# Three attention cores: row maxima from half-height products of two heads, value products in halves, causal zeroing on GpSimd, loops unrolled

## What was changed

Four things change, in all three cores unless a mask is named. The six slots stay for the columns. For the rows, slots 0 to 3 alone are used: even heads read them at partitions 0 to 63 of the old tiles, odd heads from copies q2 and k2 at partitions 64 to 127, which eight further loads a step fill (20 loads in place of 12). The two products of a pair are issued one behind the other, then their masks. The values of the two middle key tiles (in the full core of tiles 1 to 3) go in two halves of their columns, one behind each pair of column products. In the causal core the column products get no mask; GpSimd sets the future part of each key tile's exponentials to zero instead, and the values wait for that. The loops over batches are written out.

```diff
-                wait(pe, s["mx"], 8 * x.n + 2 * t + j // 2 - 1)
-                mm = nc.tensor.matmul(s.ps[:, j, 0:W], qs[x.g][0:R, j * T + t * P:j * T + (t + 1) * P],
-                                      ks[x.g][0:R, j * T:j * T + W], start=True, stop=mask is None)
...
+                wait(pe, s["mx"], 8 * x.n + 2 * t + pair - 1)
+                nc.tensor.matmul(s.ps[:, 2 * pair, 0:W], qs[x.g][0:64, 2 * pair * T + t * P:2 * pair * T + (t + 1) * P],
+                                 ks[x.g][0:64, 2 * pair * T:2 * pair * T + W], start=True, stop=mask is None)
+                mm = nc.tensor.matmul(s.ps[:, 2 * pair + 1, 0:W], q2[x.g][64:P, pair * T + t * P:pair * T + (t + 1) * P],
+                                      k2[x.g][64:P, pair * T:pair * T + W], start=True, stop=mask is None)
+                for j in (2 * pair, 2 * pair + 1):
+                    if mask == "causal":
+                        mm = nc.tensor.matmul(s.ps[:, j, t * P:W], c.identb[:, :], c.causal[:, :], start=False, stop=True)
...
-                if mask == "causal":
-                    mm = nc.tensor.matmul(out[:, q0:q0 + P], c.causal[:, :], c.identb[:, :], start=False, stop=True)
...
+            def values(x, kt, half):
...
+                width = T - q0
+                if kt == 0 or width <= P:
+                    parts = [(q0, T), None]
+                else:
+                    parts = [(q0, q0 + width // 2), (q0 + width // 2, T)]
...
+                    pe.wait_ge(s["msk"] if mask == "causal" else s["ex"], 4 * x.n + kt + 1 if mask == "causal" else 16 * x.n + 4 * kt + 4)
...
                     for j in range(GH):
                         columns(x, kt, j)
-                        if after2 is not None:
-                            rows(after2, kt, j)
-                        if j == 1:
+                        if after2 is not None and j % 2 == 0:
+                            rows(after2, kt, j // 2)
+                        if j % 2 == 1:
                             if kt:
-                                values(x, kt - 1)
+                                values(x, kt - 1, j // 2)
                             elif before is not None:
-                                values(before, TPB - 1)
+                                values(before, TPB - 1, j // 2)
...
+                        if slot < 4:
+                            at = 64 + D * slot
+                            sp.dma_start(copy_rows((q2, k2)[q][x.g][at:at + D, :], T),
+                                         src.rearrange("(h two d) n -> two d h n", two=2, d=D)[1]).then_inc(ld[x.g], 16)
...
+            def hide_future(x, kt):
+
+                pool.wait_ge(s["ex"], 16 * x.n + 4 * kt + 4)
+                block = copy_rows(pt[kt % 2], T)[:, :, kt * P:(kt + 1) * P]
+                nc.gpsimd.affine_select(out=block, in_=block, compare_op=ALU.is_ge, fill=0.0, base=0,
+                                        pattern=[[0, GH], [1, P]], channel_multiplier=-1).then_inc(s["msk"], 1)
...
+            def run(body):
...
+            for n in range(last_n + 1):
+                body(*[Step(n + d) if 0 <= n + d <= last_n else None for d in (-1, 0, 1, 2, 3)])
```

More of the change, by code:

```diff
@@ L566, in attention_core @@
     sems = ["ld0", "ld1", "ld2", "ld3", "zero", "sel", "ks", "sc", "mx", "nmd", "mt", "mc", "rp", "vs", "st", "ex",
-            "ov", "of", "ot", "norm", "dve", "pool"]
-    bufs = [("qs", NG * GH * T, BF16), ("ks_", NG * GH * T, BF16), ("pt", 2 * GH * T, F32), ("selb", GH, BF16),
+            "ov", "of", "ot", "norm", "dve", "pool", "msk"]
+    bufs = [("qs", NG * GH * T, BF16), ("ks_", NG * GH * T, BF16), ("q2", NG * GH // 2 * T, BF16),
+            ("k2", NG * GH // 2 * T, BF16), ("pt", 2 * GH * T, F32), ("selb", GH, BF16),
             ("nmf", 2 * NT, F32), ("mtb", 2 * TPB * 32, BF16), ("mrow", 2 * T, BF16),
@@ L571, in attention_core @@
     last_n = B * NG - 1
+    LOADS = 16 * 20
     with stage(k, name, sems, bufs) as s:
@@ L575, in attention_core @@
         ks = [s["ks_"][:, i * G:(i + 1) * G] for i in range(NG)]
+        q2 = [s["q2"][:, i * G // 2:(i + 1) * G // 2] for i in range(NG)]
+        k2 = [s["k2"][:, i * G // 2:(i + 1) * G // 2] for i in range(NG)]
         pt = [s["pt"][:, i * G:(i + 1) * G] for i in range(2)]
@@ L584, in attention_core, with __init__ @@
         class Step:
[L587 to L611, removed]
+            def __init__(self, n):
+                self.n, self.b, self.g, self.par = n, n // NG, n % NG, n % 2
+        def run(body):
+            for n in range(last_n + 1):
+                body(*[Step(n + d) if 0 <= n + d <= last_n else None for d in (-1, 0, 1, 2, 3)])
         def wait(eng, sem, value):
-            if not isinstance(value, int) or value > 0:
+            if value > 0:
                 eng.wait_ge(sem, value)
@@ L627, in load @@
                         src = scratch[:, m, q, x.g * GH * D:(x.g + 1) * GH * D]
-                        src = src[x.b] if isinstance(x.b, int) else src[ds(x.b, 1)].rearrange("o r n -> (o r) n")
+                        src = src[x.b]
                         sp.dma_start(copy_rows(dst[x.g][D * slot:D * slot + D, :], T),
                                      src.rearrange("(h d) n -> d h n", d=D)).then_inc(ld[x.g], 16)
+                        if slot < 4:
+                            at = 64 + D * slot
+                            sp.dma_start(copy_rows((q2, k2)[q][x.g][at:at + D, :], T),
+                                         src.rearrange("(h two d) n -> two d h n", two=2, d=D)[1]).then_inc(ld[x.g], 16)
             for u in range(3):
-                load(Step(0, u))
+                load(Step(u))
             def body(before, x, after, after2, after3):
@@ L639, in body, with rows @@
                     load(after3)
-            run(sp, body)
+            run(body)
         @s.block.tensor
         def _(pe):
-            def rows(x, t, j):
+            def rows(x, t, pair):
                 W = (t + 1) * P if tri else T
-                if j % 2 == 0:
-                    wait(pe, s["mx"], 8 * x.n + 2 * t + j // 2 - 1)
-                mm = nc.tensor.matmul(s.ps[:, j, 0:W], qs[x.g][0:R, j * T + t * P:j * T + (t + 1) * P],
-                                      ks[x.g][0:R, j * T:j * T + W], start=True, stop=mask is None)
-                if mask == "causal":
[L653 to L661, removed]
@@ new lines, in rows @@
+                for j in (2 * pair, 2 * pair + 1):
+                    if mask == "causal":
+                        mm = nc.tensor.matmul(s.ps[:, j, t * P:W], c.identb[:, :], c.causal[:, :], start=False, stop=True)
+                    elif mask == "sparse":
+                        mm = nc.tensor.matmul(s.ps[:, j, 0:W], c.identb[:, :], maskb[:, ds(x.b * (TPB * T) + t * T, W)],
+                                              start=False, stop=t > 0)
+                        if t == 0:
+                            mm = nc.tensor.matmul(s.ps[:, j, 0:P], c.fold[:, :], c.lnm[:, 0:P], start=False, stop=True)
@@ L663, in columns @@
+                mm.then_inc(s["sc"], 1)
             def columns(x, kt, j):
@@ L669, in columns @@
                 mm = nc.tensor.matmul(out[:, q0:T], ks[x.g][:, j * T + kt * P:j * T + (kt + 1) * P],
-                                      qs[x.g][:, j * T + q0:(j + 1) * T], start=True, stop=mask is None)
-                if mask == "causal":
-                    mm = nc.tensor.matmul(out[:, q0:q0 + P], c.causal[:, :], c.identb[:, :], start=False, stop=True)
-                elif mask == "sparse":
+                                      qs[x.g][:, j * T + q0:(j + 1) * T], start=True, stop=mask != "sparse")
+                if mask == "sparse":
                     mm = nc.tensor.matmul(out[:, q0:T], c.identb[:, :],
@@ L678, in columns @@
                 mm.then_inc(s["st"], 1)
-            def values(x, kt):
+            def values(x, kt, half):
                 q0 = kt * P if tri else 0
[L683 to L687, removed]
+                width = T - q0
[3 more added lines that the diff above has]
+                    parts = [(q0, q0 + width // 2), (q0 + width // 2, T)]
+                if parts[half] is None:
+                    return
+                lo, hi = parts[half]
+                if half == 0:
+                    if kt == 0:
+                        pe.wait_ge(s["vs"], x.n + 1)
+                        wait(pe, s["of"], x.n)
+                    pe.wait_ge(s["msk"] if mask == "causal" else s["ex"], 4 * x.n + kt + 1 if mask == "causal" else 16 * x.n + 4 * kt + 4)
                 for j in range(GH):
-                    mm = nc.tensor.matmul(s.ps[32 * j:32 * j + 32, 7, q0:T],
+                    mm = nc.tensor.matmul(s.ps[32 * j:32 * j + 32, 7, lo:hi],
                                           vs[x.par][:, (kt * GH + j) * 32:(kt * GH + j + 1) * 32],
-                                          pt[kt % 2][:, j * T + q0:(j + 1) * T], start=kt == 0, stop=kt == TPB - 1)
-                mm.then_inc(s["ov"], 1)
```

(54 more changed lines are left out.)

## The program it belongs to

```python
scores = jnp.einsum('bhqd,bhkd->bhqk', q, k) / math.sqrt(Hd)   # B=4, H=16, S=512, Hd=16
scores = jnp.where(causal[None, None], -jnp.inf, scores)       # layer 3; layer 0 keeps 64 keys of each query
attn = jax.nn.softmax(scores, axis=-1)
out = jnp.einsum('bhqk,bhkd->bhqd', attn, v)
```

## Baseline

| | |
|---|---|
| median of 3 runs | 2536.72 us (2531.98 to 2538.94) |
| the profiled execution's own time, its span | 2537.3 us, 2535.4 us |
| first and last exponential: sparse core (a0a) | 237.3 and 440.7 us |
| first and last exponential: full core (a1a) | 879.9 and 1082.6 us |
| first and last exponential: causal core (a3a) | 2001.6 and 2175.2 us |
| TensorE's one wait for the first load in a0a, a1a, a3a | 10.3, 14.2, 14.3 us |
| loads from the scratch: KB each, us from issue to landing in a1a | 64.0, 2.4 |
| starts of three such loads in a row on SyncE's queue | 960.33, 960.80, 961.27 us |

### Its profile

How to read it: one execution, slowest core, us unless ns; L and a number is a source line. 1 busy time by engine, 2 the same in 40 slices (tenths; PEclk the granted TensorE clock), 3 DMA queues, 4 the chain that set the end, 5 groups by cost and what they waited for, 6 DMA issues and landing times. The chain is left out here.

```text
span 2535.4 us, 28973 instructions
## 1 busy us (share of the span) xinstructions
PE 1925.8 (76%) x9188; PEld 1080.7 (43%) x9188; DVE 1511.1 (60%) x2430; ACT 909.6 (36%) x1657; POOL 141.6 (6%) x206
## 2 busy tenths in 40 slices
PE   8666999582076699935998878848838699899794
PEld 7433554331063223223445655535624355544363
DVE  4366664535735588646885237268865577479604
ACT  1223556236512377722211222421113467532320
POOL 2000000100000000030000000000000000200101
PEclk9888999796587699977998888979978799999897
DMA  5114220000001422001000010000012322000000
GB/s 174 50 67 58 58 60 25 1 0 0 0 14 66 95 63 62 26 1 67 0 0 0 0 50 1 0 0 0 1 59 75 97 68 60 1 1 0 1 0 34
DMA packets 87087, 84.60 MB, mean 33 GB/s; under 512 B 11973, under 2 KB 82131, under 8 KB 86740
## 3 DMA queue, kind: packets, MB, share of 16 engines
q1 hardware_dynamic: 86996, 83.46, 11.5%
HBM read 62.44 MB, written 20.97 MB: 33 GB/s over the span
## 5 line engine op out<-in xcount | busy, mean ns | idle before, releaser
L756 DVE TENSOR_REDUCE a1a_nmf<-a1a_ps 128x2 f32<-128x1024 f32 x128 | 152.2, 1221 | 34.8 <-PE a1a_ps L650 32.3
L1577 PE MATMUL m_r_ps<-m_wq,m_r_xfb 128*128 128x512 f32 x384 | 170.2, 605 | 3.0 <-DVE m_r_prod L1648 3.0
L841 ACT ACTIVATE a1a_pt<-a1a_ps 128x512 f32<-128x512 f32 x256 | 139.6, 599 | 57.4 <-PE a1a_ps L669 56.5
L756 DVE TENSOR_REDUCE a0a_nmf<-a0a_ps 128x2 f32<-128x256 f32 (+3 forms) x128 | 104.9, 824 | 82.7 <-PE a0a_ps L656 65.3
L841 ACT ACTIVATE a0a_pt<-a0a_ps 128x512 f32<-128x512 f32 (+3 forms) x256 | 110.0, 438 | 86.7 <-PE a0a_ps L674 58.6
L1359 PE MATMUL f0d_ps<-f_down,f0d_ob 128*128 128x256 f32 x192 | 44.4, 396 | 123.0 <-DVE f0d_ob L1329 123.0
L756 DVE TENSOR_REDUCE a3a_nmf<-a3a_ps 128x2 f32<-128x256 f32 (+3 forms) x128 | 102.4, 822 | 57.0 <-PE a3a_ps L653 56.0
L841 ACT ACTIVATE a3a_pt<-a3a_ps 128x512 f32<-128x512 f32 (+3 forms) x256 | 106.2, 437 | 58.2 <-PE a3a_ps L672 52.4
L650 PE MATMUL a1a_ps<-a1a_ks_,a1a_qs 96*128 96x512 bf16 x256 | 102.0, 412 | 19.7 <-DMA a1a_ks_<-a_scratch 14.2
L2392 PE MATMUL i_s_ps<-i_s_xfb,i_wx 128*128 128x512 f32 x256 | 115.1, 592 | 0.0
L1577 PEld LDWEIGHTS m_r_ps<-m_wq,m_r_xfb 128*128 128x128 f32 x384 | 73.8, 194 | 96.2 <-issue 89.5
(11 more groups left out here) (554 smaller groups left out, 4239.7 us busy)
## 6 DMA issues: line engine op xcount, KB each, us to landing
a0a_qs<-a_scratch SPq DMA_DIRECT2D x96, 64.0 KB, 2.8
a0a_ks_<-a_scratch SPq DMA_DIRECT2D x96, 64.0 KB, 2.8
a1a_qs<-a_scratch SPq DMA_DIRECT2D x96, 64.0 KB, 2.4
a1a_ks_<-a_scratch SPq DMA_DIRECT2D x96, 64.0 KB, 2.4
a3a_qs<-a_scratch SPq DMA_DIRECT2D x96, 64.0 KB, 2.6
a3a_ks_<-a_scratch SPq DMA_DIRECT2D x96, 64.0 KB, 2.7
tok_x1b<-in_xT SPq DMA_DIRECT2D x2, 2048.0 KB, 9.4
m_wq<-in_m_wqkv SPq DMA_DIRECT2D x1, 3072.0 KB
```

The lines of the kernel that those rows point to most:

```text
L756: nc.vector.tensor_reduce(nm[x.par][:, GH * t + 2 * pair:GH * t + 2 * pair + 2], s.ps[:, 2 * pair:2 * pair + 2, 0:W], AX.X, ALU.max, negat ...
L841: nc.scalar.activation(pt[kt % 2][:, j * T + q0:(j + 1) * T], s.ps[:, 4 + j % 2, q0:T], ACT.Exp).then_inc(s["ex"], 1)
L1577: mm = nc.tensor.matmul(s.ps[:, 2 + 2 * q + u, :], s["xfb"][:, i * T + j * P:i * T + (j + 1) * P], wq[:, i * 3 * EH + q * EH + u * T:i * 3 ...
```

## Expected

The prediction took TensorE to set the pace in all three attention cores. Its terms were summed to near +40 us, with some visits hiding in existing waits, giving 2568 us, slower (0.60); range 2505 to 2605.

## Timing with the edit

Change in run time: +1.4%.

The changed kernel took 2572.64 us (median of 4 runs, 2568.26 to 2575.48) where the kernel before took 2534.93 us (2531.98 to 2538.94 over 4 runs): the ratio is 1.0142 with a 95% interval of 1.0126 to 1.0157, so it is slower by 1.4%, 37.7 us between the two medians. The profiled execution took 2575.3 us over a span of 2573.6 us.

What follows compares the result with a forecast made beforehand.

Steps and rivals of the forecast that it cites:

- the discount to some 31: All three cores: some shape-change visits hide in waits already there, so the forecast is 2568 us despite a sum near +40.
- step of 12.4 us for the first two cores: Sparse and full cores: a step was taken to last about 12.4 us, against 11.1 us in the causal core.
- Changing the array's shape costs about 0.2 us a visit: TensorE in the cores: going to another product shape and back costs about 0.2 us; each half-height pair was expected to pay.
- Sparse core, +12 us: Sparse core: half-height row pairs, 8 in 14 steps, add about 6 us; value halves, two visits a step, add 6.
- Full core, +9 us for the halves: Full core: value products in halves add three shape-change visits a step, +9 us; half-height rows add nothing.
- Causal core, +13 us net for the wait for the select: Causal core: TensorE sheds mask products but waits for GpSimd's select, about 1.0 us long; +0.2 us a key tile, 64 tiles.
- Longer starts, +12 us: Start of each core: first load grows from 12 to 20 transfers, about 0.47 us apart; +4 us at each of three.
- The strongest way to the other side: Half-height pairs switch for nothing, TensorE sheds some 16 us in sparse and full cores, more in causal: about 2505; faster 0.27.

## Review

### Why the prediction was right

It said 2568 us, slower; 2572.64 us was measured. The main cause: half-height row products with the loads that feed them. With these alone put back to full height the kernel took 2542.89 us, 30 us less: 7.5 us less in the sparse core and 11.5 in the causal one, nothing in the full one, and the rest ahead of the cores, where TensorE's waits for the first load fell from 13.3, 17.3 and 17.4 us to 10.1, 14.2 and 14.2.

That the total came within 5 us is in part luck. As written, the terms add up to 46 us (6, 6, 9, 13 and 12), not to the 40 it named, and the discount to some 31, for visits that hide, was not worked out. The full core then took 8.5 us less than its term, and in the causal core 13 us for the select came to nothing while 11.5 us that had no term took their place. Its step of 12.4 us for the first two cores was also read short (13.2 and 12.8 us from one of ScalarE's casts to the next), but no term uses it.

Point by point:

- **Changing the array's shape costs about 0.2 us a visit, and a half-height pair pays it.** Right. The pair starts 0.1 us late and the product behind it 0.1 us late, while the saving is one product: 0.21 us at 512 columns, 0.14 on average under a mask. With both products of a pair on the same half of the array, so that nothing ran side by side, the sparse core grew by another 15.8 us, the price of one product in each of 112 visits (0.14 us on average). This agrees with two statements of the Trainium skill: "TensorEngine Tiling (Array Packing)", section "Key Properties", says that changing the tiling mode drains TensorE; "TensorE: Matmul & The Clock Gate", section "Part 3: Packing small matmuls — row/col tiling", says that products in different row groups start about 4 ns apart, and here the starts lie at most 0.01 us apart. The price of the change, about 0.1 us each way, is the traces'.
- **Sparse core, +12 us (6 for rows, 6 for value halves).** Right: 14.8 us, 7.5 for the rows and 7.4 for the halves by the runs that undo one of them, beside rounding.
- **Full core, +9 us for the halves.** Too large: 2.0 us (203.2 with the halves, 201.2 without), and +0.5 over the kernel before in all. The weight loads of the column products there had waited 78.9 us for ScalarE with the values whole and waited 46.6 us with the halves, so most of the extra visits seem to have fallen into waits; the prediction had allowed for that in its total, not in this term.
- **Causal core, +13 us net for the wait for the select.** The total was near (9.8 us) and the cause wrong. TensorE does wait 13.0 us for the select in all, but the mask products that it no longer does were worth as much: with the mask put back on TensorE the time from first to last exponential is 182.8 us against 183.4, and select and halves together, on top of loops written out, leave it at 171.9. The term was a gross wait counted as net. The select took 637 ns, not 1.0 us. What really cost there is what the sum had left out: the half-height visits, 6.6 us, which it priced for the sparse and full cores only, and the twenty loads a step, 4.9 us. The two were parted by loading the copies in the first batch only (178.5 us, between 183.4 and the 171.9 of full-height rows). The loads cost because twenty issues at 0.47 us and a landing of 2.1 us make 11.5 us, longer than the 11.0 us of a causal step with full-height rows and twelve loads. Writing the loops out took back 1.7 us: 6.6 + 4.9 - 1.7 = 9.8.
- **Longer starts, +12 us, by eight more issues at 0.47 us.** Right in size, 11.6 us (4.3, 1.6 and 5.7), and mostly in the reason. In the causal core the first product starts 2.7 us after the twentieth issue, where it started 2.9 us after the twelfth, and TensorE's wait for the first load grew by 3.0 to 3.1 us in each core. The sum did not have that TensorE then waits another 2.1, 1.1 and 3.1 us for the second step's loads. For twelve loads closer issues alone do not help: with these issued from two queues in 2.8 us the first product came no sooner, because the bytes arrived at the same 130 GB/s. The twenty loads on one queue moved 102 GB/s over the first 12 us.
- **Writing out the loops** was not in the sum. Alone it made the kernel faster by 0.3% (2529.18 us).

The strongest way to the other side needed half-height pairs that switch for nothing. They don't. A version that keeps each part only where it pays (half-height pairs in the full core alone, directly ahead of the value products; the select in the causal core with a third buffer and an extra pair of columns to work in; the sparse core as before; loops written out; the first loads on two queues, which gained nothing) took 2515.51 us, 0.8% less than the kernel before.

### What to carry to other kernels

A product packed beside another saves one product's streaming time and costs two changes of the array's shape, here 0.2 us together: between full-height products it broke even at 512 bf16 columns and lost below, and it gained where visits in other shapes stand next to each other and a change is shared. Work moved off a bound engine must be booked on both sides: what the engine sheds and what it now waits for. Here the select gained nothing until its consumers were put later and it had a third buffer, and then 10.1 us; which of the two did it was not parted. And extra loads in a pipelined step cost nothing inside the steps until their issues and the landing outlast the step, which the core with the shortest step reached first; at the start of each core, where TensorE waits for the first of them, they cost in any case (3.0 to 3.1 us of waiting each here).

### What the runs showed of the hardware

The half-height shape is paid in the lower half of the array too (0.15 us behind a 128-column product that needs 0.06), so it is the shape and not the position that counts. At the start of the causal core two issuing queues moved the first loads at 131 to 133 GB/s where one moved 118 to 143, with the DMA engines' share at 1.2 in place of 0.4 to 0.5. The copies q2 and k2 are 32 KB a load, and their issues stand as far apart (0.47 us) as those of 64 KB, so a load of half the size takes as much time on the queue.
